# One attention and expert-FFN kernel: the second half's work ahead of the join of two paths, and expert weights through two queues

### What does this kernel compute?

```python
x = x + xattn(layernorm(x), ctx)            # x (1,1024,128), ctx (1,6404,96)
#   attn = softmax(clip(q @ k.T * 8**-0.5, -10000, 10000)); nan anywhere -> 1/Nkv
#   xattn = (attn @ v) @ Wo + bo
y = layernorm(x)
main = gelu(y @ W1m + b1m) @ W2m + b2m      # hidden 512
probs = softmax(mean(y, axis=1) @ w_gate + b_gate)
top_vals, top_idx = top_k(probs, 2)         # 2 of 8 experts, one choice for the whole sequence
gate_w = top_vals / sum(top_vals)
expert_out = sum_k gate_w[k] * (gelu(y @ W1e[top_idx[k]] + b1e[top_idx[k]]) @ W2e[top_idx[k]] + b2e[top_idx[k]])
a = clip(alpha, 0.1, 1.0)
out = x + a * main + (1 - a) * expert_out
```

### What was edited?

The second half's transposes and projection on TensorE, and the copy, residual and statistics on VectorE that belong to them, stand at the end of each path of the `If` instead of once behind it. ScalarE loads the second expert's weights on its own queue, after the four main-FFN activations of the second half; SyncE loads the first expert's. The one semaphore for all loads becomes one for each expert's first weights, one for each expert's second weights and one for both biases; TensorE waits for `w1_in[0]`, and for `w1_in[1]` only ahead of the second expert. TensorE's own wait for `b1s_ready` is gone (ScalarE waits for it where it reads the bias).

```diff
@@ -301,8 +301,9 @@
 
         y_psum, y_taken, logit_psum, exp_gate, topk_ready, mix_ready, mixb_psum, mixb_taken = (
             sem(n) for n in ("y_psum", "y_taken", "logit_psum", "exp_gate", "topk_ready", "mix_ready", "mixb_psum", "mixb_taken"))
-        experts_in, w2_scaled, hid_psum, hid_ready, ffn2_done, bsum_ready, b1s_ready, rows_taken = (
-            sem(n) for n in ("experts_in", "w2_scaled", "hid_psum", "hid_ready", "ffn2_done", "bsum_ready", "b1s_ready", "rows_taken"))
+        w2_scaled, hid_psum, hid_ready, ffn2_done, bsum_ready, b1s_ready, rows_taken = (
+            sem(n) for n in ("w2_scaled", "hid_psum", "hid_ready", "ffn2_done", "bsum_ready", "b1s_ready", "rows_taken"))
+        w1_in, w2_in, b2_in = [sem(f"w1_in{e}") for e in range(TOPK)], [sem(f"w2_in{e}") for e in range(TOPK)], sem("b2_in")
         msum_ready, ffn_psum, res_ready, out_stored = sem("msum_ready"), sem("ffn_psum"), sem("res_ready"), sem("out_stored")
 
         block = stack.enter_context(nc.Block())
@@ -357,6 +358,13 @@
             act.activation(v9[:, 4 * c:4 * c + n, :, 0:D], po[nth % 2][:, 0:n * P].rearrange("p (t h d) -> p t h d", h=H, d=D),
                            ACT.Copy).then_inc(v_done, 1)
 
+
+        def load_expert(engine, e):
+
+            i = engine.value_load(topi[0:1, e:e + 1], min_val=0, max_val=E - 1)
+            engine.dma_start(w1s[:, e, :], w1e[bass.ds(i, 1), :, :].rearrange("e d n -> (e d) n")).then_inc(w1_in[e], 16)
+            engine.dma_start(w2s[:, e, :, :], w2e[bass.ds(i, 1), :, :].rearrange("e (c p) d -> p (e c) d", p=P)).then_inc(w2_in[e], 16)
+            engine.dma_start(b2rows[0:1, 1 + e, :], b2e[bass.ds(i, 1), :]).then_inc(b2_in, 16)
 
         @block.sync
         def _(sp):
@@ -397,11 +405,7 @@
                 sp.wait_ge(qst_in[0], 16 * GH)
 
             sp.wait_ge(topk_ready, 1)
-            for e in range(TOPK):
-                i = sp.value_load(topi[0:1, e:e + 1], min_val=0, max_val=E - 1)
-                sp.dma_start(w1s[:, e, :], w1e[bass.ds(i, 1), :, :].rearrange("e d n -> (e d) n")).then_inc(experts_in, 16)
-                sp.dma_start(w2s[:, e, :, :], w2e[bass.ds(i, 1), :, :].rearrange("e (c p) d -> p (e c) d", p=P)).then_inc(experts_in, 16)
-                sp.dma_start(b2rows[0:1, 1 + e, :], b2e[bass.ds(i, 1), :]).then_inc(experts_in, 16)
+            load_expert(sp, 0)
             for n, (t0, t1) in enumerate(OUT_TILES):
                 sp.wait_ge(res_ready, n + 1)
                 sp.dma_start(out[0, t0 * P:t1 * P, :].rearrange("(t p) c -> p t c", p=P), xn[:, t0:t1, :]).then_inc(out_stored, 16)
@@ -522,7 +526,11 @@
 
             act.wait_ge(xnT_psum, 2 * NHALF)
             act.activation(xnT[:, BANK:NQ], bank(4), ACT.Copy, accum_out=msum[:, 1:2]).then_inc(xnT_ready, 1)
-            for n in range(CB + TOPK * CB * NHALF):
+            for n in range(CB):
+                hidden(n)
+            act.wait_ge(topk_ready, 1)
+            load_expert(act, 1)
+            for n in range(CB, CB + TOPK * CB * NHALF):
                 hidden(n)
 
 
@@ -658,6 +666,12 @@
             def take_first_attT():
                 dve.wait_ge(attT_psum, 1)
                 v.tensor_copy(attT[:, 0:BANK], po[EPI_BANK][:, :]).then_inc(attT_ready, 1)
+
+            def second_half_residual(link):
+
+                dve.wait_ge(attT_psum, NHALF)
+                v.tensor_copy(attT[:, BANK:NQ], bank(4)).then_inc(attT_ready, 1)
+                residual(1, bank(5), link)
 
             def first_half_main(link):
 
@@ -790,6 +804,7 @@
                 take_sums(NP - 1)
                 dve.wait_ge(tok_psum, 1)
                 normalise(NP - 1, bank(0)).then_inc(attention_done, NHALF)
+                second_half_residual(flink)
             with dve.Else():
                 glink = chain(gen_step)
                 glink(v.memset(gen[:, :], 0.0))
@@ -841,12 +856,10 @@
                     last = v.copy_predicated(att_tok[:, t, :], vmean[:, 1, :].bitcast(U32), vmean[:, 0, :])
                 last.then_inc(attention_done, NHALF)
                 first_half_main(glink)
+                second_half_residual(glink)
 
 
             tlink = chain(tail_step)
-            dve.wait_ge(attT_psum, NHALF)
-            v.tensor_copy(attT[:, BANK:NQ], bank(4)).then_inc(attT_ready, 1)
-            residual(1, bank(5), tlink)
             dve.wait_ge(std_ready, 3)
             scale_rows(halves[1])
 
@@ -874,10 +887,11 @@
             dve.wait_ge(mixb_psum, 1)
             v.tensor_copy(mixb[:, 1:3], bank(MIX_BANK)[:, 0:TOPK]).then_inc(mixb_taken, 1)
             dve.wait_ge(mixb_taken, 1)
-            dve.wait_ge(experts_in, 16 * 3 * TOPK)
             for e in range(TOPK):
+                dve.wait_ge(w2_in[e], 16)
                 v.tensor_scalar(w2s[:, e, :, :], w2s[:, e, :, :], mixb[:, 1 + e:2 + e], None, ALU.mult).then_inc(w2_scaled, 1)
             dve.wait_ge(mix_ready, 1)
+            dve.wait_ge(b2_in, 16 * TOPK)
             tlink(v.tensor_scalar(bsum[0:1, 1, :], b2rows[0:1, 0, :], mix[0:1, 0:1], None, ALU.mult))
             tlink(v.scalar_tensor_tensor(bsum[0:1, 2, :], b2rows[0:1, 1, :], mix[0:1, 1:2], bsum[0:1, 1, :], ALU.mult, ALU.add))
             v.scalar_tensor_tensor(bsum[0:1, 0, :], b2rows[0:1, 2, :], mix[0:1, 2:3], bsum[0:1, 2, :], ALU.mult, ALU.add).then_inc(bsum_ready, 1)
@@ -1118,6 +1132,9 @@
                 for a in range(QT // 2):
                     last = tr(bank(0)[:, a * P:(a + 1) * P], oraw[:, (NP - 1) % 2, a * P:(a + 1) * P], ident[:, :])
                 last.then_inc(tok_psum, 1)
+                pe.wait_ge(attention_done, NHALF)
+                att_transpose(1, bank(4))
+                project_out(1, bank(5))
             with pe.Else():
                 with pe.Fori(0, H) as h:
                     with pe.Fori(0, QT) as t:
@@ -1149,10 +1166,8 @@
                 xn_transpose(0, po[EPI_BANK])
                 for cb in range(CB):
                     first_main(cb)
-
-            pe.wait_ge(attention_done, NHALF)
-            att_transpose(1, bank(4))
-            project_out(1, bank(5))
+                att_transpose(1, bank(4))
+                project_out(1, bank(5))
 
             def first_layer(e, steps):
                 for r in steps:
@@ -1199,12 +1214,12 @@
             second_layer(0, 1)
             pe.wait_ge(mix_ready, 1)
             mm(bank(MIX_BANK)[:, 0:TOPK], ones[0:1, :], mix[0:1, 1:3], start=True, stop=True).then_inc(mixb_psum, 1)
-            pe.wait_ge(experts_in, 16 * 3 * TOPK)
-            pe.wait_ge(b1s_ready, 1)
+            pe.wait_ge(w1_in[0], 16)
             first_layer(1, range(CB * NHALF))
             pe.wait_ge(mixb_taken, 1)
             pe.wait_ge(bsum_ready, 1)
             mm(bank(MIX_BANK)[:, P:2 * P], ones[0:1, :], bsum[0:1, 0, :], start=True, stop=True).then_inc(bsumb_psum, 1)
+            pe.wait_ge(w1_in[1], 16)
             first_layer(2, range(CB * NHALF))
             for e in range(1, TOPK + 1):
                 for half in range(NHALF):
```

### What did one profiled run look like?

The page is one execution under the profiler, slowest core; times in us unless marked ns, Lnnn a source line. Parts: engine busy times, 40 slices in busy tenths (PEclk is TensorE's granted clock), DMA queues, the critical chain, the costliest instruction groups (busy, mean ns, idle before and its releaser), DMA issues.

```text
span 828.6 us, 13067 instructions
## 1 busy us (share of the span) xinstructions
PE 748.6 (90%) x5338; PEld 228.1 (28%) x5338; DVE 553.2 (67%) x760; ACT 726.7 (88%) x587; POOL 20.7 (2%) x36
## 2 busy tenths in 40 slices
PE   5988999999989998999899999999999999998788
PEld 3642222222222222222232222222222222221447
DVE  4643488589856885788932985888768886891220
ACT  3769999999989997999979999999999999997341
POOL 8000000000000000000000000000000000000000
PEclk9989999999999999999999999999999999998899
DMA  5268141111111111111111111111111110000010
GB/s 182 105 182 266 48 142 49 33 33 48 33 32 33 49 32 33 49 32 48 33 32 32 32 45 36 33 44 37 33 48 32 48 34 1 1 1 1 4 51 26
DMA packets 21084, 42.15 MB, mean 51 GB/s; under 512 B 3079, under 2 KB 6525, under 8 KB 21021
## 3 DMA queue, kind: packets, MB, share of 16 engines
q1 hardware_dynamic: 19996, 40.49, 16.4%
q0 software_dynamic: 480, 0.66, 0.2%
q10 hardware_dynamic: 544, 0.12, 0.1%
HBM read 33.13 MB, written 8.13 MB: 50 GB/s over the span
## 4 chain that ended last, share of the span: by engine, by line
PE 43%; ACT 27%; issue 21%; DVE 7%; DMA 1%; SPq 1%; POOLq 0%; POOL 0%; ACTq 0%; DVEq 0%
ACT region_ctxT L497 26%; PE po L1089 21%; PE ps L1028 11%; PE ps L1164 2%; PE po L1183 1%; PE po L931 1%; PE ps L920 1%; DVE dres L773 1%; DVE dres L770 1%; DMA region_ctx<-in_ctx 1%; DVE region_kT L767 1%; DVE dres L765 1%; PE po L1028 1%; PE po L1077 1%; PE ps L908 1%
## 5 line engine op out<-in xcount | busy, mean ns | idle before, releaser
L497 ACT ACTIVATE region_ctxT<-ps 128x1536 f32<-128x1536 f32 x500 | 680.2, 1516 | 37.2 <-PE ps L1028 36.9
L1089 PE MATMUL po<-region_ctxT,v 128*9 128x512 f32 x2984 | 394.4, 601 | 1.2 <-ACT region_ctxT L497 1.2
L1028 PE MATMUL ps<-qst,region_k 32*128 32x512 f32 x1492 | 252.3, 495 | 46.8 <-ACT region_ctxT L497 45.8
L1028 PEld LDWEIGHTS ps<-qst,region_k 32*128 32x128 f32 x1492 | 97.7, 182 | 411.4 <-ACT region_ctxT L497 361.1
L737 DVE TENSOR_SCALAR region_kT<-po 128x512 f32<-128x512 f32 x108 | 74.5, 689 | 136.9 <-PE po L1028 136.7
L740 DVE SCALAR_TENSOR_TENSOR region_kT<-region_kT,po 128x512 f32<-128x512 f32 x108 | 73.4, 680 | 0.4
L1089 PEld LDWEIGHTS po<-region_ctxT,v 128*9 128x9 f32 x2984 | 44.4, 88 | 103.4 <-issue 95.8
L776 DVE SCALAR_TENSOR_TENSOR dres<-region_kT,dres 128x1024 f32<-128x1024 f32 x54 | 66.1, 1225 | 1.8
L773 DVE SCALAR_TENSOR_TENSOR dres<-region_kT,dres 128x1024 f32<-128x1024 f32 x54 | 65.8, 1218 | 0.3
L765 DVE SCALAR_TENSOR_TENSOR dres<-region_kT 128x1024 f32<-128x1024 f32 x54 | 65.7, 1217 | 0.0
L767 DVE SCALAR_TENSOR_TENSOR region_kT<-region_kT 128x1024 f32<-128x1024 f32 x54 | 65.7, 1217 | 0.0
(11 more groups left out here) (191 smaller groups left out, 297.2 us busy)
## 6 DMA issues: line engine op xcount, KB each, us to landing
region_k<-k_dram SPq DMA_DIRECT2D x80, 320.0 KB, 3.2
k_dram<-kparts SPq DMA_DIRECT2D x18, 320.0 KB, 4.3
qst<-q_dram SPq DMA_DIRECT2D x16, 128.0 KB
region_ctx<-in_ctx SPq DMA_DIRECT2D x2, 624.0 KB, 9.8
q_dram<-region_k SPq DMA_DIRECT2D x2, 512.0 KB, 2.7
k_dram<-kparts SPq DMA_DIRECT2D x2, 322.0 KB, 5.4
region_ctx<-in_ctx SPq DMA_DIRECT2D x1, 576.0 KB, 8.0
xres<-in_x SPq DMA_DIRECT2D x1, 512.0 KB, 4.4
```

The lines of the kernel that those rows point to most:

```text
L497: act.activation(probs[:, t % NPR, :], ps[t % NSB][:, :], ACT.Exp, scale=ESCALE).then_inc(exp_ready, 1)
L1028: return mm(dst, kst[r, kt * P:(kt + 1) * P], qst[r, g, queries], start=True, stop=True)
L1089: last = mm(dst[QUAD * j:QUAD * j + V9, :], w, src, start=first, stop=last_one, skip_group_check=True)
```

### What were the times without the change?

| | before |
|---|---|
| device time, median of 3 runs | 830.57 us (828.7 to 833.89) |
| profiled execution: its own time / span of the profile | 830.38 us / 828.6 us |
| TensorE (PE) busy | 748.6 us (90%) |
| ScalarE (ACT) busy | 726.7 us (88%) |
| VectorE (DVE) busy | 553.2 us (67%) |
| mean granted TensorE clock | 0.984 |

### What happened to the run time?

About level: a run takes 0.39% less time than it did.

| | before | after |
|---|---|---|
| device time, median | 832.05 us (22 runs, 828.32 to 835.23) | 828.76 us (22 runs, 826.37 to 831.45) |
| ratio after / before | | 0.9961, 95% interval 0.9947 to 0.9975 |
| profiled execution: its own time / span | 830.38 us / 828.6 us | 828.07 us / 826.3 us |
| mean granted TensorE clock | 0.984 | 0.983 |

The kernel before was run again beside the change; the median of its 22 runs is 1.5 us above that of the three known ahead. The ratio is a gain of 2.1 to 4.4 us of 832.05. Of the 34 runs of the kernel before that were taken beside the experiments, 13 ran at a granted clock of 0.984 and took 829.7 to 830.8 us, and 18 ran at 0.979 or less and took 831.6 to 835.1 us; the profiled one is like the former.

A forecast was written before the change was run, and what follows sets the result against it. Behind the last pass TensorE was taken to set the time. From 830.57 us, +0.7 us for the move ahead of the join and -2.6 us for the expert loads gave 828.7 us, range 825.8 to 831.3.

The forecast's parts named there:

- TensorE sets the time from the join to the end: Behind the last pass: TensorE runs almost without a break from join to end, but for two idle stretches, 3.19 and 2.71 us.
- The loads were forecast at -2.6 us: Ahead of the experts: first expert's weights in by about 794, so TensorE's 2.71 us wait falls away, -2.6 us.
- the join would not vanish but follow the projection: Second half: transposes begin at about 772.9, projection ends at about 776.7, and the join comes behind it, before the second layer.
- the latter cost nothing, as forecast: Ahead of the scaling: VectorE's residual and statistics are ready in time even if VectorE pays a join of its own.
- the sum for this move: Join moved behind the projection: second layer begins at 779.9, against 779.13 before; about +0.7 us, so the move gives nothing.
- a join of 3.2 us: Behind the projection's end on TensorE: 3.2 us from about 776.7 to 779.9, where the second layer begins.
- the 4.99 us of before: Second layer on TensorE, begun at 779.9 behind the join: taken to last 4.99 us.
- the base: Time of the kernel before, from which the forecast was summed: 830.57 us.

### Why was the prediction right on the time, and where its steps missed?

The gain comes from TensorE's wait ahead of the first expert. Before, TensorE waited 2.71 us there for one semaphore that counted all six loads of both experts; with a semaphore of its own for the first expert's first weights the wait was 0.57 us. With the loads changed alone the kernel took 0.9964 of the time before (0.9946 to 0.9982), as much as the whole change (0.9961, 0.9947 to 0.9975); with the second half's work moved ahead of the join alone it took 0.9997 (0.9977 to 1.0016).

- That TensorE sets the time from the join to the end was right: what the whole change gained ahead of the experts stayed, and from the first expert to the end of the span both kernels need 31.59 us.
- The loads were forecast at -2.6 us, with the first weights in before TensorE needs them. The mechanism was right and the size a little off: the weights landed at 794.66, 0.57 us too late, and the traced gain is 2.1 us. What was mis-sized is the sharing with the second queue. With all six loads on one queue and the same separate semaphores, TensorE did not wait at all, the way from the second half's normalised transposes to the first expert took 10.27 us instead of 10.92 (13.05 before the change), and the kernel took 0.994 of the time before (0.9921 to 0.9959): the second queue brought nothing that can be seen, since the second expert's weights are needed 7 us later, and in the changed kernel it delayed the first. The Trainium skill, "DMA: Bandwidth & Descriptors", section "Issuing engines are not separate DMA queues", says that transfers started by different engines run on the same DMA engines and interleave, so that a second issuer saves its issue time only. The traces agree: from issue to landing the first weights took 2.8 us where the experts load one after the other, and 3.4 and 3.8 us in the changed kernel, where both load at once. Which queue issues first matters too: in the changed kernel ScalarE issued the second expert's weights 0.25 us ahead, and the first expert's took the 3.8 us; in the kernel without the general path's code SyncE was 0.15 us ahead with the first expert's, and these took 2.7 us although both queues loaded.
- That the join would not vanish but follow the projection was right, for both engines: TensorE was idle for 2.16 us behind the projection, VectorE for 2.77 us ahead of the scaled rows, and the latter cost nothing, as forecast, since these ended at 782.37 us and TensorE's transposes came at 783.79. With the general path's code left out on both engines the first was gone and the second back at the 1.13 us of a wait for GpSimd, and the stretch from VectorE's last product to the second half's normalised transposes fell from 10.62 to 7.21 us. So both idle times come from the branch over the other path's code.
- The step that failed is the sum for this move: "a join of 3.2 us" added behind the projection's end, which made it +0.7 us. The traces show TensorE's branch start with the last work handed over ahead of it and not at that work's end: it took 3.54 us from 774.7, the projection having started at 774.66, and so ended about 2 us behind the projection. In the three kernels with the move and the general path, projection and idle time together took 3.73, 3.73 and 3.88 us, whether the projection itself took 1.57, 1.16 or 2.07 us. From the end of VectorE's last product to the second layer it was 5.22 us, against 6.26 before; the forecast had about 7.0. The second part that the sum left out is the clock: it put the second layer at the 4.99 us of before, but with more of it at 1.2 GHz its matmuls took 5.57 us, while the transposes and the projection, now partly ahead of the clock's fall, took 0.96 us less together. In all, the stretch from VectorE's last product to the second half's normalised transposes took 11.09 and 10.90 us without the move, and with it 10.62, 10.49 and, where TensorE's clock fell ahead of the projection, 11.97: up to half a microsecond gained where the clock allows, not 0.7 lost, and nothing that the times can tell (0.9977 to 1.0016).
- The Trainium skill, "Runtime: NRT & Kernel Launch", section "Instruction fetch mechanics", says that a taken branch to code which isn't among the pages fetched ahead has to wait for a DMA that brings it. The traces agree with a stall at the branch: 1.8 to 2.6 us idle behind the projection with the general path's code in between, and none without it. VectorE's own branch takes 0.05 us, but 1.0 us behind it one packet of 8 KB starts on a queue that carries instructions (q14; at 779.3 in the changed kernel, 773.6 before); without the general path's code that queue moves nothing from 770 to 790 us. For TensorE it is not shown what the branch's 3.5 us are made of: a packet of 16 KB (q8) comes 0.9 us behind its start, but one comes about then without the branch, too.
- The forecast time came out within 0.1 us of the measured one by luck, two errors against each other: the base, the median of three runs, was 1.5 us low, and the gain was put at 1.9 us, where the times say 3.3 (2.1 to 4.4) and the two traced stretches 2.6 (join 0.47, loads 2.13). The difference of 0.7 us between stretches and times lies inside the interval. A candidate for it, not shown to be the cause: the long wait can cost more than its own length. In the profiled execution with the move alone the clock fell again behind the 2.69 us of wait, and the first expert's matmuls took 10.08 instead of 7.13 us; the profiled execution of the kernel before had no such fall, and its own time was 830.38 us, with a median of 832.05.

### What carries over to other kernels?

Where several loads end on one semaphore, look at which of them the waiting engine needs first: a semaphore of its own for that one can bring the whole gain, and a second queue beside it may only make the first load share the DMA engines, above all if the other queue issues first. Work moved across the join of two paths does not get rid of the join; ask what stands behind it in the new place, and count the branch from the moment the last work ahead of it is handed over, not from that work's end. Where TensorE idles, its clock may fall, so the cost shows in the work behind the idle time too.

### What did the runs show of the hardware?

The branch over a long general path that is never run took TensorE 3.4 to 3.8 us, counted from about the start of the last work handed over ahead of it; 1.8 to 3.2 us of this TensorE was idle. With the second half's work moved ahead of the join VectorE waited 2.7 to 2.9 us behind its branch, against the 1.13 us of a wait that it had anyway. The changed kernel without that code took 0.9927 of the time before (0.9906 to 0.9948), with it 0.9961 (0.9947 to 0.9975).

TensorE's clock fell to 1.2 GHz once around the join in the profiled execution of every kernel with the general path's code: in the idle time, at or just behind its end, or already ahead of the projection or in it. It stayed low through half to nearly all of the second layer, whose 32 matmuls took 4.99 to 6.76 us. In the kernel without the general path's code they took 3.74 us at full clock, and the clock fell later, behind idle times of 0.98 and 0.78 us: of 3.4 us saved at the join, 1.6 us was lost again in the first layer, of which 0.6 us was made good because the wait for the weights fell away. In the kernel with the move alone it fell a second time behind 2.69 us of wait for the expert loads, and the first expert's matmuls took 10.08 us instead of 7.13.
